# Reordered transfers and small operations at the stage joints of a fused attention and feed-forward block

**Profiler page.** The page is one execution under the profiler, slowest core; times in us unless marked ns, Lnnn a source line. Parts: engine busy times, 40 slices in busy tenths (PEclk is TensorE's granted clock), DMA queues, the critical chain, the costliest instruction groups (busy, mean ns, idle before and its releaser), DMA issues.

```text
span 3090.7 us, 38986 instructions
## 1 busy us (share of the span) xinstructions
PE 3002.1 (97%) x13728; PEld 2351.0 (76%) x13728; DVE 2276.9 (74%) x3403; ACT 1652.7 (53%) x3031; POOL 1188.7 (38%) x860
## 2 busy tenths in 40 slices
PE   7999999999999999999899999999999999999999
PEld 7766777766777677676667778888878888788787
DVE  6798888998899898898987477765565556455653
ACT  2478787877788787887766143332322223332231
POOL 1234334433344343343333234444344444444730
PEclk9999999999999999999999999999999999999999
DMA  3434333343343433433643845632442223667874
GB/s 117 126 110 135 88 116 113 101 144 107 104 135 85 127 100 104 139 92 97 212 123 119 259 137 179 197 122 102 184 164 102 102 103 114 227 194 230 264 247 133
DMA packets 287139, 437.05 MB, mean 141 GB/s; under 512 B 30752, under 2 KB 166048, under 8 KB 276576
## 3 DMA queue, kind: packets, MB, share of 16 engines
q1 hardware_dynamic: 286944, 434.56, 44.2%
HBM read 297.61 MB, written 136.31 MB: 140 GB/s over the span
## 4 chain that ended last, share of the span: by engine, by line
PE 81%; DVE 11%; ACT 2%; DMA 2%; POOL 2%; issue 1%; SPq 1%; ACTq 0%
PE ps L839 19%; PE ps L840 19%; PE ps L841 19%; PE ps L911 6%; PE ps L930 6%; PE ps L942 6%; PE ps L947 6%; DVE mx L1283 4%; DVE pl L1305 3%; POOL traw L1544 1%; DVE wl L1255 1%; SPq L1559 1%; ACT ph L1065 1%; ACT pu L1064 1%; PE ps L872 1%
## 5 line engine op out<-in xcount | busy, mean ns | idle before, releaser
L1064 ACT ACTIVATE pu<-ps 128x512 f32<-128x512 f32 x1024 | 617.5, 603 | 339.3 <-PE ps L930 336.2
L1480 POOL TENSOR_TENSOR pl<-pu,ph 128x512 fp32r<-128x512 f32 x315 | 429.3, 1363 | 952.0 <-ACT ph L1065 951.4
L1283 DVE TENSOR_REDUCE mx<-ps 128x1 f32<-128x512 f32 x1024 | 696.5, 685 | 118.1 <-PE ps L911 107.6
L1065 ACT ACTIVATE ph<-ps 128x512 fp32r<-128x512 f32 x1024 | 616.2, 602 | 0.0
L1305 DVE TENSOR_TENSOR pl<-pu,ph 128x512 fp32r<-128x512 f32 x709 | 554.0, 782 | 57.7 <-ACT ph L1065 54.6
L839 PE MATMUL ps<-bh,gh 128*128 128x512 f32 x1208 | 472.3, 391 | 7.4 <-DVE gu L1402 2.5
L841 PE MATMUL ps<-bl,gh 128*128 128x512 f32 x1208 | 471.6, 390 | 0.0
L840 PE MATMUL ps<-bh,gl 128*128 128x512 f32 x1208 | 471.4, 390 | 0.0
L911 PE MATMUL ps<-kst,qst 96*128 96x512 f32 x1024 | 415.9, 406 | 21.2 <-DVE mx L1283 20.0
L930 PE MATMUL ps<-qst,kst 98*128 98x512 f32 x1024 | 410.1, 401 | 6.0 <-ACT ph L1065 5.2
L942 PE MATMUL ps<-ph,vt 128*65 128x512 f32 x1024 | 412.3, 403 | 0.8 <-ACT uu L1071 0.8
(11 more groups left out here) (139 smaller groups left out, 5236.2 us busy)
## 6 DMA issues: line engine op xcount, KB each, us to landing
graw<-in_wgu SPq DMA_DIRECT2D x42, 1024.0 KB, 5.2
sraw<-a_d SPq DMA_DIRECT2D x56, 704.0 KB, 5.0
wraw<-in_wqkv SPq DMA_DIRECT2D x24, 1024.0 KB, 5.5
qst<-q_d SPq DMA_DIRECT2D x192, 128.0 KB, 2.9
kst<-k_d SPq DMA_DIRECT2D x192, 128.0 KB, 3.0
a_d<-hs SPq DMA_DIRECT2D x88, 256.0 KB, 2.1
traw<-in_wd SPq DMA_DIRECT2D x77, 256.0 KB, 5.3
tt<-in_wd SPq DMA_DIRECT2D x77, 256.0 KB, 5.3
```

What stands on the lines that cost most here:

```text
L1064: e.activation(pu[sl][:, :], bk[:, :], ACT.Exp, scale=SCALE).then_inc(s["a_p"], 1)
L1065: e.activation(ph[sl][:, :], bk[:, :], ACT.Exp, scale=SCALE).then_inc(s["a_ph"], 1)
L1283: e.reduce_max(mx[:, j % 2, t, half:half + 1], ps[2 + bank_of["a", j, t, half]][:, :], AX.X).then_inc(s["v_mx"], 1)
L1480: e.tensor_tensor(pl[sl][:, :], pu[sl][:, :], ph[sl][:, :], ALU.subtract).then_inc(s["g_pl"], 1)
```

**Timings so far.**

| What | Value |
|---|---|
| Median of three timed runs | 3089.93 us |
| Profiled execution: own time, span | 3092.47 us, 3090.7 us |
| TensorE busy | 3002.1 us (97%) |
| VectorE, ScalarE, GpSimd busy | 2276.9 us (74%), 1652.7 us (53%), 1188.7 us (38%) |
| Share of the chain that ended last | TensorE 81%, VectorE 11% |
| Mean granted TensorE clock | 0.992 |
| TensorE's wait for `gu` L1402, at the batch joint | 2.5 us |
| TensorE's wait for `bh<-b_d`, at the batch joint | 1.9 us |
| TensorE's wait for `ct<-n_d`, at the output projection | 0.6 us |
| VectorE and GpSimd, 128x512 float32 sum of two tiles | 0.69 us and 1.3 us |

**Reference program.**

```python
qkv = layernorm(x) @ attn_qkvw + attn_qkvb          # q, k, v per head
probs = softmax(q @ k.T * 32 ** -0.5)
ctx = probs @ v
x = x + ctx @ attn_ow + attn_ob
xt = layernorm(x)
x = x + (silu(xt @ W_gate.T) * (xt @ W_up.T)) @ W_down.T
```

**Patch.** The last division is done by VectorE on two buffers, and its steps stand at other distances in the list. The table `marks` ends at 2376 units of background work in place of 2400 (three units are the three matmuls of one product). The statistics of the last output tile stand seven products into the gate and up stage. The weight sums `gs` are asked for seven products ahead of their use in place of five, and their fourth sum is a step of its own, `gs4`, behind the second operand's split. The first two down-weight slices of the second product are loaded and added ahead of the stores of the last hidden parts, with fewer waits, and the load of the fourth S operand (`hin` 3) stands ahead of the weight loads that follow.

```diff
-    follow["cin"] = lambda c, half: [(14 if c < B * KT - 1 else 7, ("cdiv", c, half))]
-    follow["cdiv"] = lambda c, half: [(5 if c < B * KT - 1 else 4, ("ch", c, half))]
-    follow["ch"] = lambda c, half: [(2 if c < B * KT - 1 else 1, ("cl", c, half))]
+    follow["cin"] = lambda c, half: [(14 if c < B * KT - 1 else 8, ("cdiv", c, half))]
+    follow["cdiv"] = lambda c, half: [(5 if c < B * KT - 1 else 2, ("ch", c, half))]
+    follow["ch"] = lambda c, half: [(2 if c < B * KT - 1 else 2, ("cl", c, half))]
-    follow["osum"] = lambda n, half: [(1, ("ostat", n)), (1, ("ystore", n))] if half else []
+    follow["osum"] = lambda n, half: [(1, ("ostat", n))] * (n < B * TT - 1) + [(1, ("ystore", n))] if half else []
...
                     defer(5, "gs", 0)
+                    defer(12, "gs4", 0)
...
-    marks = [(0, 112), (190, 960), (238, 1184), (262, 1280), (462, 2144), (512, 2400)]
+    marks = [(0, 112), (190, 960), (238, 1184), (262, 1280), (462, 2144), (512, 2376)]
...
+    then(0, 6, ("ostat", B * TT - 1))
...
     for i, (u, q) in enumerate(order):
+        v, r = order[min(i + AHEAD_G + 2, len(order) - 1)]
+        if r == 0 and v % NF < NU:
+            step("gs", v)
...
-                    if r == 0 and v:
-                        step("gs", v)
                     split.add((v, r))
                     step("gsp", v, r)
+                    if v and r == 1 and v % NF < NU:
+                        step("gs4", v)
...
     step("hs", hidden // 2 - 1)
+    for f in range(2):
+        step("tload", CH + f)
+        step("tadd", CH + f)
     step("ast", hidden // 2 - 1)
...
+        if v == 0:
+            step("hin", 3)
         if q < 6:
             for f in range(TAKEN[j], TAKEN[j + 1]):
-                step("tload", CH * (q + 1) + f)
-                if len(PARTS[q + 1]) > 1:
-                    step("tadd", CH * (q + 1) + f)
+                if q or f > 1:
+                    step("tload", CH * (q + 1) + f)
+                    if len(PARTS[q + 1]) > 1:
+                        step("tadd", CH * (q + 1) + f)
...
-        if v + 3 < visits:
+        if 3 < v + 3 < visits:
             step("hin", v + 3)
...
-                    act.wait_ge("g_cs", 2 * n)
+                    if c == B * KT - 1:
+                        act.wait_ge("v_cs", 2 * (half + 1))
+                    else:
+                        act.wait_ge("g_cs", 2 * n)
...
+                elif what == "cdiv":
+                    c, half = at_
+                    if c == B * KT - 1:
+                        dve.wait_ge(f"d_c{half}", 96 if half else 96 * of_part(c, half))
+                        e.tensor_tensor(ca[half][:, :], ca[half][:, :], cb[half][:, :], ALU.add).then_inc(s["v_cs"], 1)
+                        dve.wait_ge("v_cs", 2 * half + 1)
+                        e.tensor_tensor(ca[half][:, :], ca[half][:, :], cr[half][:, :], ALU.mult).then_inc(s["v_cs"], 1)
...
                     if len(PARTS[q]) > 1:
                         sp.wait_ge("g_t", of_combined(m - 3))
-                        for i in (3, 2, 1, 6, 4, 5, 0):
-                            sp.wait_ge(f"d_a{i}", 16 * CH * B)
+                        if (m - CH) % 3 == 2:
+                            for i in (3, 2, 1, 6):
+                                sp.wait_ge(f"d_a{i}", 16 * CH * B)
...
+                    for a in (4, 5):
+                        sp.wait_ge(f"d_a{a}", 16 * CH * B)
```

More of the change, by code:

```diff
@@ L657 @@
         "p_a", "v_mx", "v_mm", "p_m", "v_mh", "v_ml", "d_m0", "d_m1", "p_st", "a_p", "a_ph", "g_pl", "v_pl", "p_pv",
-        "a_u", "d_u0", "d_u1", "d_z0", "d_z1", "v_r", "d_r0", "d_r1", "d_c0", "d_c1", "g_cs", "a_ch", "v_cl", "d_cs",
+        "a_u", "d_u0", "d_u1", "d_z0", "d_z1", "v_r", "d_r0", "d_r1", "d_c0", "d_c1", "g_cs", "v_cs", "a_ch", "v_cl", "d_cs",
         "d_o0", "d_o1", "a_oh", "v_ol", "d_bo", "d_ct0", "d_ct1", "d_ct2", "d_xr0", "d_xr1", "d_xr2", "g_xr", "p_o", "v_o", "v_os",
@@ L1484, in pool_program @@
                     n = of_part(c, half)
[L1485 to L1489, removed]
+                    if n < 2 * B * KT - 1:
+                        pool.wait_ge("d_c0", 96 * n)
+                        e.tensor_tensor(ca[0][:, :], ca[0][:, :], cb[0][:, :], ALU.add).then_inc(s["g_cs"], 1)
+                        pool.wait_ge("g_cs", 2 * n - 1)
+                        e.tensor_tensor(ca[0][:, :], ca[0][:, :], cr[0][:, :], ALU.mult).then_inc(s["g_cs"], 1)
                 elif what == "xbo":
@@ L1499, in pool_program @@
                     if u % NF < NU:
-                        (a11, a12), (a21, a22) = ([graw[u % 2][:, kind, 4 * k:4 * k + 4, :] for k in range(2)] for kind in range(2))
+                        a11, a21, a22 = (graw[u % 2][:, kind, 4 * k:4 * k + 4, :] for kind, k in ((0, 0), (1, 0), (1, 1)))
                         s0, s1 = (gs[u % 2][n][:, :, :] for n in range(2))
@@ L1512, in pool_program @@
                         e.tensor_tensor(s1, s0, a11, ALU.subtract).then_inc(s["g_s"], 1)
-                        pool.wait_ge("g_s", of_weights(u, 2))
-                        pool.wait_ge("v_gl", of_operand(u, 1))
-                        e.tensor_tensor(s1, a12, s1, ALU.subtract).then_inc(s["g_s"], 1)
+                elif what == "gs4":
+                    u, = at_
+                    s1 = gs[u % 2][1][:, :, :]
+                    pool.wait_ge("g_s", of_weights(u, 2))
+                    pool.wait_ge("v_gl", of_operand(u, 1))
+                    e.tensor_tensor(s1, graw[u % 2][:, 0, 4:8, :], s1, ALU.subtract).then_inc(s["g_s"], 1)
                 elif what == "hs":
```

**Forecast.** TensorE, busy 97% of the span, was taken to bound the kernel nearly everywhere. Gains of 4.5 + 1 + 3.5 + 6 = 15 us, less 1 us, gave 3076 us, range 3070 to 3083 us.

**After the run.** The kernel needs nearly the same time, 0.35% less.

The kernel after took 3079.2 us in the median of six runs (3075.08 to 3087.9), beside 3089.57 us for the kernel before. The ratio is 0.9965 with a 95% interval of 0.9955 to 0.9976, so 7.4 to 13.9 us were won, most likely 10.8. The profiled execution took 3078.37 us, with a span of 3076.6 us.

The account below looks back on a forecast made before the run.

Parts of the forecast that it names:

- four gains: First joint 4.5 us, start of gate and up products 1 us, batch joint 3.5 us, entry to the down product 6 us.
- a charge: 1 us taken off the sum, since background work leaving attention only pays where TensorE limits that stage.
- the first joint: Between attention and output projection: faster VectorE division frees the output sum, moved background work fills the rest; 4.5 us.
- the batch joint: New weight sums stood behind four hidden sums on GpSimd; 4 us lost, asked sooner wins 3.5 us.
- one gain: Start of gate and up products: 1.5 us of statistics off VectorE shortens the 2.5 us wait for block remainders; 1 us.
- the entry to the down product: Fourth operand's load goes first, 4 to 5 us sooner, against a 5.4 us stop; 6 us.
- a discount on what the low clock had cost: Entry to the down product: 6 us taken, where 7.5 us were lost with the clock at 0.71.
- the context should be out some 2.5 us sooner: Behind attention: VectorE does a tile in 0.69 us, GpSimd's additions and products take about 1.3 us each.
- its rival: Attention held by VectorE, 5.4 us added; blocked division holds output sums, GpSimd order delays hidden sums; about 3096 us, slower 0.04.
- a filler: Behind attention: moved background work fills the rest of the wait for the context; part of the 4.5 us.

**Why the prediction came out as it did.**

The forecast was 3076 us, in a range of 3070 to 3083 us, and the kernel took 3079.2 us against 3089.57 us for the kernel before. The direction and the range held. The forecast was the sum of four gains less a charge. The largest of them came by most of its mechanism; at the first joint and at the batch joint the traces show about 3 us each, at the first for another reason than the forecast gave; and one gain did not exist. That the sum still came near is in part luck.

The main cause of the gain is the entry to the down product, where loads of operand and weights were asked for sooner. There TensorE had stood 5.4 us for the fourth hidden operand and then run at half clock: 11 matmuls in a stretch of 10 us that holds 45. In the kernel after, there are 46 at full clock. The part of the change that acts there won 6.8 us when it was the only one made (3082.76 us, ratio 0.9978, 0.9969 to 0.9987), and with that part alone left out, 4.9 us were won of the full 10.8. The traces put the gain at 8.4 us, in each of the five kernels that have this part. The forecast had 6 us, with a discount on what the low clock had cost; in the traces the clock came back in full, while the timed runs, 5.9 and 6.8 us, lie near the forecast.

The forecast said that the operand's load now goes ahead of six weight loads, and took the order in the queue for the reason. That is half of it. With the order alone changed and the weight slices asked for as late as before, the kernel took 3087.64 us (ratio 0.9994, 0.9985 to 1.0003). The fourth operand came in time, but the fifth stood in the queue behind a weight load that waited for the additions of late slices, and TensorE stopped 4.1 us one visit later. The stop is gone only where the slices are asked for ahead of the last stores as well, with the fewer waits that this needs: their transfers and additions are then under way while the hidden parts are still being made.

At the first joint, between the end of attention and the output projection, the forecast had 4.5 us less a charge of 1 us, from VectorE dividing the last context in 0.69 us a tile where GpSimd needed 1.3 us. The traces show 2.9 us there, charge included (271.8 us in place of 274.7 us from the 6743rd to the 5594th matmul from the end), but not from that. With the division put back on GpSimd the kernel took 3077.23 us, and TensorE did not stop at the joint at all; the stretch took 269.9 us. With the division on VectorE and the background work put back ahead of the end of attention, it took 3082.11 us, TensorE stood 6.7 us, more than the 3.6 us of the kernel before, and the stretch took 276.8 us. So moving eight products of background work behind the end of attention, by the table that spreads this work, carries the gain, and the division on VectorE takes part of it back. The step that failed is "the context should be out some 2.5 us sooner": the low part of the last context starts at 1703.67 us with VectorE's division and at 1703.68 us with GpSimd's. VectorE, which has to take its steps in list order, waited for the division's loads, and an output sum that frees an accumulator for TensorE waited behind it. The forecast had named this hold-up only in its rival.

The forecast also took the moved work for a filler. The traces don't show that: with VectorE dividing, TensorE meets the stop after 76 matmuls behind attention with the old table as with the new one. Three loads for the output projection moved along with the background work, and they had stood in SyncE's queue ahead of the store of the inverted sums, which the division loads again. With these loads gone from its front the store landed 8.4 us behind the last matmul of attention in place of 13.2 us, and the last low part of the context started at 21.2 us in place of 25.0 us. All eight traces agree with this, four with the old table and four with the new; no run moved these loads alone.

The charge, put at 1 us in the forecast for background work that leaves attention, can be read from the traces. From the 6743rd matmul from the end to the last one of attention the four kernels with the old table took 159.1 to 159.2 us, and the four with the new one 155.0 to 155.2 us: 4.1 us less for 24 matmuls that fill 5.4 us. The charge was about 1.3 us.

The 1 us for the deferred statistics was not there. TensorE's wait for the block remainders at the start of the gate and up products is 2.3 us in both kernels. Ahead of these remainders VectorE sat idle for 0.88 us, waiting for ScalarE's high parts, so 1.5 us of statistics before that idle time held nothing up.

At the batch joint the forecast had 3.5 us from weight sums asked for earlier, which had stood behind four hidden sums on GpSimd. That stop, 2.54 us in the kernel before, is gone, in the kernel after and in all three other kernels with early sums. But the joint's waits are as long in all as they were: 1.85, 0.45 and 2.54 us before, 1.85, 1.95, 0.34 and 0.61 us after. A stop of 1.95 us came in its place, since GpSimd's sums, asked for earlier, fell beside VectorE's operations and stretched them, here to 1.31 and 1.77 us from 0.7 us each. The 3.0 us that the trace of the kernel after gains over the joint come from the clock, which stayed full there where it had twice gone to half. Whether the clock falls there is not settled by the early sums: of the four traces with them two have one fall at the joint, and of the four without them one has none. Yet over the joint the four with early sums, 56.1 to 57.2 us, are all faster than the four without, 57.8 to 59.7 us. With the sums asked for as late as before, the stretched operations were short again, a stop of 2.0 us behind the hidden sums was back, and the kernel took 3081.26 us, ratio 0.9968 (0.9954 to 0.9981) beside 0.9965: no difference that can be told, and room for the forecast 3.5 us in the intervals. VectorE was busy for 2287.1 us there, 28.8 us less than in the kernel after, with as many instructions.

On the way to the joint the kernel after lost 1.8 us to small waits, of which the longest was 0.6 us. They came where VectorE's operations were stretched, two of them to 3.16 us from 1.66 us, but the three other kernels with early sums have the stretch (2.60 to 2.85 us) without the waits, so this loss is largely that one trace's.

This stretch fits what the Trainium skill says in "SBUF — State Buffer", section "SBUF: two separate sides": a VectorE instruction with two inputs from SBUF and a GpSimd instruction that reads SBUF contend for a shared pair of ports, and one waits for the other's whole instruction. The traces agree in kind: the stretched operations, 3.16 us for two and 1.77 us for one, read two SBUF tiles, and those that read PSUM kept 0.68 us. GpSimd's own sums grew too, from 1.3 us to 1.62 and 1.74 us.

The two traces differ by 14.1 us where the ratio gives 10.8 us. 1.4 us of that lead were there before the first matmul whose place the change moves. The rest fits what the clock does. A stop of the same length does not always cost the same: the 2.3 us wait at the start of the gate and up stage left the clock at 1.00 in the kernels before and after, and took it to half for a while in four of the six experiments. A trace is one draw of this, and the trace of the kernel after has no low stretch behind the end of attention, the trace of the kernel before four.

**What to carry to other kernels.**

Where one engine issues all transfers in order, look not only at the load that is late but at what each load behind it waits for: moving the late one ahead alone can pass the stop to the next. Ask too what stands in the queue ahead of a small store that a long chain waits for: with three loads out of its way it landed 4.8 us sooner here. Before a step is moved to a faster engine, see what stands behind it in that engine's list; a step that waits there for a transfer holds up everything that follows. GpSimd work moved beside VectorE work that reads two SBUF tiles lengthens both, so a sum that is asked for sooner can bring a new stop for the one that it ends. And before a small wait is put down to a change, see whether the other kernels with the same change have it.

**What the runs showed of the hardware.**

The same stop may or may not lower TensorE's clock. The stretch from 1822 to 1850 us holds the 2.3 us wait for `bl`; in the kernel after:

```profile
1822.00:1850.00 28.00, 25.48 (x112) 1.00 0.26 104
```

and in the kernel with the division back on GpSimd:

```profile
1822.00:1850.00 28.00, 25.49 (x105) 0.94 0.19 74
```

The busy time is the same, but 7 matmuls fewer start, which is 7 x 0.227 = 1.6 us lost. In eight traces with this wait, four lost it and four did not. The stop of over 5 us at the entry to the down product was followed by a low clock in both traces that have it, 0.71 and 0.73. The Trainium skill says in "TensorE: Matmul & The Clock Gate", section "What's actually happening", that the watch on TensorE's activity runs free and does not start anew with the kernel, so that the point at which the clock changes varies. The four and four agree with that.

VectorE and GpSimd slow each other without sharing any data: two VectorE operations took 3.16 us beside GpSimd's sums and 1.66 us away from most of them.
